# Context attention and the routing behind it as one software pipeline, a reordered last phase, and a gated expert run in loops of four tiles

## The diff under test

- Attention and routing of layer 2 become one phase of 22 steps without a loop. Step s works the scores of block s, the update of x of block s-2, the routing of block s-3 and the scatters of block s-4. The softmax inverse is no longer multiplied into the probabilities; the update of x does it, with the inverse as its scalar operand. The output bias is added to x by GpSimd ahead of that, and one of the two normalisations is computed by ScalarE, with a shift that GpSimd computes.
- In the last phase the order of the operations in a step changes on TensorE, ScalarE and VectorE, the probabilities have two buffers, and the mask's matmul stands apart from the scores'.
- In the gated run TensorE and VectorE loop over four tiles instead of two, and TensorE reads the expert's number between the two halves of the gate and up projections instead of right before the down projection.

The class JointNorm is moved, and how far its second block runs behind becomes an argument:

```diff
+class JointNorm:
...
+    def __init__(self, nc, ph, sem, res, behind):
...
+    def blocks(self, s):
+
+        return ([(s + 3, 0)] if s + 3 < NB else []) + ([(s - self.behind, TB)] if 0 <= s - self.behind < NB else [])
...
+    def power(self, pool, s):
+
+        c = self.columns(s)
+        pool.wait_ge(self.var_done, s + 4)
+        after(pool, self.front_done, at_most(s + 3))
+        after(pool, self.back_done, at_most(s - self.behind))
+        pool.tensor_tensor(self.rstd[:, c], self.var[:, c], self.res.minus_half[:, c], ALU.pow).then_inc(self.rstd_done, 1)
+        pool.wait_ge(self.rstd_done, s + 4)
+        pool.tensor_tensor(self.shift[:, c], self.moments[:, c, 0], self.rstd[:, c], ALU.mult).then_inc(self.product_done, 1)
+        pool.wait_ge(self.product_done, s + 4)
+        pool.tensor_scalar(self.shift[:, c], self.shift[:, c], -1.0, None, ALU.mult).then_inc(self.shift_done, 1)
...
+    def normalise(self, act, s, i, first, xhat, free_sem, free_count):
+
+        act.wait_ge(self.shift_done, s + 3)
+        after(act, free_sem, free_count)
+        for t in range(TB):
+            xt = self.res.x[:, bass.ds(i * TB + t, 1), :].rearrange("p a d -> p (a d)")
+            op = act.activation(xhat[:, t, :], xt, ACT.Identity, bias=self.shift[:, first + t:first + t + 1],
+                                scale=self.rstd[:, first + t:first + t + 1])
+        op.then_inc(self.back_done if first else self.front_done, 1)
+
+    def normalise_here(self, dve, s, i, xhat):
+
+        dve.wait_ge(self.rstd_done, s + 3)
+        for t in range(TB):
+            xt = self.res.x[:, bass.ds(i * TB + t, 1), :].rearrange("p a d -> p (a d)")
+            op = dve.tensor_scalar(xhat[:, t, 0:D], xt, self.moments[:, TB + t, 0:1], self.rstd[:, TB + t:TB + t + 1], ALU.subtract, ALU.mult)
+        op.then_inc(self.back_done, 1)
```

The joined phase (the bodies of the operations not shown are those of before under new names):

```diff
+def attend_and_route(nc, res, sem, routed, weights):
...
+            b_out = res.row("L2_xattn_b_out").unsqueeze(1).to_broadcast([P, TB, D])
+
+            def add_bias(i):
+                pool.wait_ge(ln.front_done, i + 1)
+                xb = res.x[:, tiles(i), :]
+                pool.tensor_tensor(xb, xb, b_out, ALU.add).then_inc(shifted, 1)
+
             def step(s, q, h):
-                if peeled(s) + 2 < NB and q % 2 == 0:
-                    ln.power(pool, h * 2 + q // 2 + 1)
-                if isinstance(s, int) and s == 3:
+                if 0 <= s + 1 < NB:
+                    add_bias(s + 1)
+                if -3 < s < NB + 2:
+                    ln.power(pool, s)
+                if s == 4:
                     dp.blank_rows(pool)
-                dp.scatter(pool, s, q, rows)
-            run_fours(pool, step, NB)
+                if 4 <= s:
+                    dp.scatter(pool, s - 4, q, rows)
+
+            run_steps(step, -2, NB + 4)
             for q in range(4):
                 pool.wait_ge(dp.scattered[q], dp.scatters() * NB // 4)
 
...
             def step(s, q, h):
-                if peeled(s) + 1 < NB:
-                    route(s + 1, (q + 1) % 4)
-                dp.ranks(pe, s, bank_k)
-
-            route(0, 0)
-            run_fours(pe, step, NB)
+                if 1 <= s <= NB:
+                    turn_prob(s - 1, (q + 1) % 2)
+                if 2 <= s < NB + 2:
+                    project(s - 2)
+                if 3 <= s:
+                    turn_back(s - 3, (q + 1) % 4)
+                if 0 <= s + 1 < NB:
+                    scores(s + 1, (q + 1) % 2, h * 2 + (q + 1) // 2)
+                if 3 <= s:
+                    route(s - 3)
+                if 1 <= s <= NB:
+                    attend(s - 1, (q + 1) % 2, h * 2 + (q - 1) // 2)
+                if 0 <= s + 2 < NB:
+                    turn_front(s + 2)
+                if 3 <= s:
+                    dp.ranks(pe, s - 3, bank_k)
+
+            run_steps(step, -2, NB + 3)
...
             def step(s, q, h):
-                if peeled(s) + 1 < NB:
-                    turned(s + 1)
-                exponentials(s)
-                if isinstance(s, int) and s == NB - 4:
+                if 0 <= s < NB:
+                    exponentials(s, q % 2)
+                if 3 <= s:
+                    turned_back(s - 3)
+                if 1 <= s <= NB:
+                    turned_prob(s - 1)
+                if 0 <= s - 6 < E2:
+                    split(s - 6)
+                if 0 <= s + 2 < NB:
+                    ln.normalise(act, s, s + 2, 0, xhat, xT_ps, s + 2)
+                if 1 <= s <= NB:
+                    attention(s - 1)
...
+            def inverses(i, q):
+                dve.wait_ge(exp_done, i + 1)
+                after(dve, x_done, i - 3)
+                dve.reciprocal(inv[:, q, :], total[:, :]).then_inc(inv_done, 1)
+
+            def residual(i, q):
+                dve.wait_ge(out_ps, i + 1)
+                dve.wait_ge(shifted, i + 1)
+                dve.wait_ge(inv_done, i + 1)
+                for t in range(TB):
+                    xt = res.x[:, bass.ds(i * TB + t, 1), :].rearrange("p a d -> p (a d)")
+                    op = dve.scalar_tensor_tensor(out=xt, in0=bank_o[:, bass.ts(t, P)], scalar=inv[:, q, t:t + 1], in1=xt,
+                                                  op0=ALU.mult, op1=ALU.add)
+                op.then_inc(x_done, 1)
...
             def step(s, q, h):
-                n = peeled(s)
-                route(s)
-                shares(s)
-                dp.place(dve, s, q, bank_k)
-                if n == NB - 1:
+                attending, routing, placing = 0 <= s < NB, 3 <= s < NB + 3, 4 <= s
+                if attending:
+                    maximum(s)
+                if placing:
+                    dp.place_rows(dve, s - 4, bank_k)
+                if routing:
+                    after(dve, eT_ps, s - 6)
+                    after(dve, dp.scattered[(q + 1) % 4], dp.scatters() * ((s - 3) // 4))
+                    ln.normalise_here(dve, s, s - 3, rows[:, 0, (q + 1) % 4, :, :])
+                if placing:
+                    dp.place_picked(dve, s - 4)
+                if 2 <= s < NB + 2:
+                    residual(s - 2, (q + 2) % 4)
+                if placing:
+                    share(s - 4)
+                if 2 <= s < NB + 2:
+                    dve.wait_ge(x_done, s - 1)
+                if s > -3:
+                    ln.statistics(dve, s)
+                if placing:
+                    dp.place_sum(dve, s - 4)
+                if s > -3:
+                    ln.aggregate(dve, s)
+                if placing:
+                    dp.place_index(dve, s - 4, q)
+                if s == NB + 3:
                     dp.count_tiles(dve)
                     dp.make_tables(dve, past[:, :], skipped[:, :])
-                if n + 2 < NB:
-                    normalise(s + 2, (q + 2) % 4, h + (q >= 2))
-                if n + 3 < NB and q % 2 == 1:
-                    ln.statistics(dve, s + 3, h * 2 + q // 2 + 2)
-                if not isinstance(s, int):
-                    one = bass.ds(s - 4, 1)
-                    dve.wait_ge(split_hi, s - 3)
-                    dve.tensor_tensor(w1_lo[:, one, :], w1_raw[:, one, :], w1_hi[:, one, :].bitcast(F32), ALU.subtract).then_inc(split_done, 1)
+                if routing:
+                    logit(s - 3)
+                if s > -3:
+                    ln.variance(dve, s)
+                if routing:
+                    tops(s - 3)
+                if 0 <= s - 7 < E2:
+                    split(s - 7)
+                if routing:
+                    indices(s - 3)
+                    negative_top(s - 3)
+                    first_index(s - 3)
+                if attending:
+                    inverses(s, q)
+                if routing:
+                    choose(s - 3)
+                if 2 <= s < NB + 2:
+                    dp.mark(dve, s - 2, (q + 2) % 4, (s - 2) // 4, rows)
 
             dp.setup(dve)
-            dp.mark(dve, 0, 0, 0, rows)
...
 PHASES = [phase_gated_cross_attention, phase_swiglu_experts, phase_sigmoid_and_quantised,
-          phase_attention_projected_out, phase_best_expert, phase_masked_attention_and_affine]
+          phase_attention_and_best_expert, phase_masked_attention_and_affine]
```

The last phase (TensorE, ScalarE, VectorE):

```diff
             def step(s, q, h):
+                if 1 <= s <= NB:
+                    turn_prob(s - 1, (q + 1) % 2)
+                if 4 <= s:
+                    expert(s - 4)
                 if 0 <= s + 1 < NB:
                     queries(s + 1)
                 if 1 <= s <= NB:
-                    turn_prob(s - 1)
-                if 4 <= s:
-                    expert(s - 4)
-                if 1 <= s <= NB:
                     attend(s - 1, (q + 1) % 2, h * 2 + (q - 1) // 2)
-                if 0 <= s + 1 < NB:
-                    scores(s + 1, (q + 1) % 2, h * 2 + (q + 1) // 2)
                 if 2 <= s < NB + 2:
                     turn_back(s - 2, (q + 2) % 4)
                 if 0 <= s + 2 < NB:
                     turn_front(s + 2)
```

(133 more changed lines are left out.)

490 lines of the change are left out of this document (141 added, 349 removed).

## What the kernel has to compute

```python
# layer 0, ffn: a shared expert and the 2 best of 7 routed SwiGLU experts (hidden 512)
h = silu(x @ w_gate[e]) * (x @ w_up[e]);  y = h @ w_down[e]
# layer 2, xattn: layernorm, attention over the context within one batch element, output projection
q = layernorm(x);  p = softmax(q @ ctx.T / sqrt(128));  x = x + (p @ ctx) @ W_out.T + b_out
# layer 2, ffn: the best one of 8 experts (hidden 256), scaled by its softmax share
n = layernorm(x);  logits = n @ Wr + br;  e = argmax(logits);  share = softmax(logits)[e]
x = x + share * expert(e, n)
# layer 3: masked attention over the context, then for each token the best of 16 pairs of scale and bias
```

## The kernel as it stood

| | |
|---|---|
| time, median of 3 runs | 1858.67 us (1856.76 to 1860.1) |
| profiled execution | 1857.85 us, span 1856.0 us |
| mean granted TensorE clock | 0.841 of full speed |
| busy share of the span | PE 77%, DVE 67%, ACT 46%, POOL 42% |
| attention of layer 2: first score maximum to last update of x | 1209.8 to 1309.7 us |
| routing of layer 2: setup to last scatter | 1310.6 to 1428.7 us |
| last phase | about 1625 to 1856 us |

### Its profile

How to read it: one execution, slowest core, us unless ns; L and a number is a source line. 1 busy time by engine, 2 the same in 40 slices (tenths; PEclk the granted TensorE clock), 3 DMA queues, 4 the chain that set the end, 5 groups by cost and what they waited for, 6 DMA issues and landing times. The chain is left out here.

```text
span 1856.0 us, 36693 instructions
## 1 busy us (share of the span) xinstructions
PE 1425.4 (77%) x9246; PEld 1168.5 (63%) x9247; DVE 1237.2 (67%) x4353; ACT 853.7 (46%) x2159; POOL 779.9 (42%) x896
## 2 busy tenths in 40 slices
PE   4999978998899999995965556478542886578886
PEld 3888857776899999993642333367432665355554
DVE  3888877776455555547977888778775554446655
ACT  2777733332344444331327888645222232446553
POOL 1222136766244444441129999511465566111110
PEclk9999989999899999997985666589555999668785
DMA  6111001113211111113410000022211222212210
GB/s 227 41 40 40 17 17 43 43 42 82 75 51 53 51 53 51 50 47 114 127 34 1 1 0 0 6 89 87 102 36 58 70 74 61 81 57 75 69 58 29
DMA packets 95265, 104.40 MB, mean 56 GB/s; under 512 B 12756, under 2 KB 70758, under 8 KB 94280
## 3 DMA queue, kind: packets, MB, share of 16 engines
q1 hardware_dynamic: 78512, 67.66, 12.6%
q0 software_dynamic: 12928, 26.67, 4.1%
q10 hardware_dynamic: 3736, 9.07, 1.4%
HBM read 69.73 MB, written 33.62 MB: 56 GB/s over the span
## 5 line engine op out<-in xcount | busy, mean ns | idle before, releaser
L2201 POOL DMA_INDIRECT routed_back<-i_result,i_dest x140 | 136.3, 974 | 216.0 <-ACT i_result L2298 192.6
L2333 DVE TENSOR_TENSOR norm_rows<-norm_rows,i_bank_u 128x512 f32<-128x512 f32 x140 | 96.3, 688 | 159.7 <-ACT norm_rows L2289 159.7
L1684 POOL DMA_INDIRECT routed_rows_in<-norm_rows,f_row_slot x128 | 127.2, 993 | 66.8 <-issue 66.8
L2263 PE MATMUL i_bank_y<-down_sb,norm_rows 128*128 x1120 | 140.0, 279 | 2.1 <-issue 0.7
L2263 PEld LDWEIGHTS i_bank_y<-down_sb,norm_rows 128*128 128x128 f32 x1120 | 130.3, 192 | 9.9 <-issue 9.4
L2289 ACT ACTIVATE norm_rows<-i_bank_g 128x512 f32<-128x512 f32 x140 | 83.7, 598 | 113.7 <-PE i_bank_u L2252 113.7
L1149 POOL TENSOR_TENSOR d_ln_rstd<-d_ln_var,minus_half 128x8 f32<-128x8 f32 (+1 forms) x20 | 28.3, 1416 | 219.6 <-DVE d_ln_var L1141 208.0
L2252 PE MATMUL i_bank_g<-i_x_hi,i_mine 128*128 128x256 f32 x560 | 113.8, 296 | 2.5 <-DVE i_x_lo L2321 2.5
L2252 PE MATMUL i_bank_u<-i_x_hi,i_mine 128*128 128x256 f32 x560 | 107.7, 285 | 0.0
L1933 ACT ACTIVATE f_silu<-f_bank_g 128x512 f32<-128x512 f32 x64 | 38.2, 597 | 125.3 <-PE f_bank_u L1870 120.1
L2328 DVE CAST i_mine<-f_parts 128x2048 fp32r x70 | 85.7, 1225 | 9.3 <-PEq L1828 9.1
(11 more groups left out here) (414 smaller groups left out, 4548.4 us busy)
## 6 DMA issues: line engine op xcount, KB each, us to landing
i_rows<-routed_rows_in SPq DMA_DIRECT2D x70, 130.0 KB
b_returned_y<-routed_back SPq DMA_DIRECT2D x32, 256.0 KB, 3.5
j_rows<-routed_rows_in SPq DMA_DIRECT2D x72, 64.5 KB
x_sb<-in_x SPq DMA_DIRECT2D x16, 256.0 KB, 2.7
a_ctxT<-in_ctxT SPq DMA_DIRECT2D x16, 256.0 KB, 2.7
b_ctxT<-in_ctxT SPq DMA_DIRECT2D x16, 256.0 KB
c_ctxT<-in_ctxT SPq DMA_DIRECT2D x16, 256.0 KB, 2.7
c_ctx<-in_ctx SPq DMA_DIRECT2D x16, 256.0 KB, 2.8
```

The source lines that it names most:

```text
L1684: pool.indirect_dma_start(out=self.r.rows_in, out_offset=bass.IndirectOffsetOnAxis(ap=index, axis=0), in_=rows[:, c, p, t, :], in_offset=N ...
L2201: pool.indirect_dma_start(out=routed.back, out_offset=bass.IndirectOffsetOnAxis(ap=dest[:, q, a, 0:1], axis=0), in_=result[:, q % 2, a, :] ...
L2263: op = pe.matmul(bank_y[p][:, bass.ts(a, D)], hid[:, p, c // 2, c % 2, bass.ts(a, P)], down[:, bass.ds(e, 1), c, :].rearrange("p a d -> p ...
L2333: dve.tensor_tensor(hid[:, p, k, :, :], silu[:, k, :, :], bank_u[k][:, :].rearrange("p (a n) -> p a n", a=2), ALU.mult)\
```

## Forecast, written ahead of the run

VectorE was taken to bound layer 2's attention, waits its routing, TensorE the gated run, a circle of waits the last phase. 1858.7 - 39 - 37 - 6 = 1777 us, put at 1783 for longer circles; range 1750 to 1822.

## On the chip

Run time went down by 5.9%.

The changed kernel took 1748.91 us (median of 4, 1746.02 to 1757.77), against 1859.38 us for the kernel before beside it (1856.76 to 1862.1): a ratio of 0.9414, 95% interval 0.9376 to 0.9452. That is 110 us less. The profiled execution took 1746.96 us, with a span of 1745.1 us and a mean granted TensorE clock of 0.870 (0.841 before).

What follows compares the result with a forecast made beforehand.

Steps and rivals of the forecast that it cites:

- The terms of the forecast: Whole kernel: 39 us less in layer 2's joined attention and routing, 37 in the last phase, 6 in the gated run.
- The term: Joined attention and routing of layer 2: 9.5 us a step with waits, 185 us for the phase, 39 us less.
- 37 us were forecast: Last phase: two probability buffers and the new order remove the exponentials' wait; 2.5 us over 15 steps, 37 us less.
- The step failed that named what closes the steps afterwards: Last phase: update, statistics, GpSimd's power, normalisation and turned probabilities then close the circle, about 11.5 to 12.5 us.
- the circle of the prediction: Last phase: waits through update, statistics, GpSimd's power, normalisation and turned probabilities, about 11.5 to 12.5 us a step.
- 6 us were forecast: Gated run: earlier read and half as many loop ends save 6 of 9.4 us idle at the down projection's weight load.
- The 6 us that the prediction added for circles that might turn out longer: Whole kernel: likeliest time put at 1783 us instead of the summed 1777, since one of the circles may turn out longer.
- The way to slower: Joined phase: TensorE keeps half clock, 13 us a step, about 235 us; last phase loses 12; kernel about 1876 us.

## Afterwards

### Why the time came out 110 us lower, and where the prediction was right or short

The main cause is twofold. Attention and routing of layer 2, 225.6 us as two phases, take 175.0 us as one pipeline: the work of the two now runs at the same time, with VectorE busy 140.8 and GpSimd 120.6 of 175.0 us, where it was 169.0 and 90.0 of 225.6, and VectorE has less of it; with that phase alone changed the kernel ran at 0.9725 of the time before. And the last phase, 280.4 us, takes 232.1, because ScalarE's exponentials no longer wait for the transposes of the block before; with only that phase put back the time returned from 1749 to 1797 us, and a second buffer for the probabilities, added to that kernel alone, brought it to 1747 us. The gated run gave 7.9 us.

The terms of the forecast came to 82 us, and the stretches to 110.8: 11.6 us more in the joined phase, 11.3 more in the last, 1.9 more in the gated run, 3.1 in a phase that had no term, and 0.9 elsewhere.

- **The joined phase.** The prediction had about 8.2 us of VectorE and 8.9 of GpSimd in a step, 9.5 us a step with waits, and 185 us for the phase, 39 less. That GpSimd would bind held: the steps are 9.1 us apart, which is GpSimd's own add, power, small operations and four scatters with the gaps ahead of them, and it waited 1.1 us for VectorE in ten steps. The term was mis-sized. It counted 13 full steps, 124 us, and 61 us of filling, draining and setup; with 13 steps of 9.1, 118 us, there are 57 for the rest, together 175.0, so 50.6 less instead of 39. VectorE's 8.2 us came near the 8.4 that it was busy by luck: its own work was 7.3 us, so the change took off 3.1 us and not 2.2, and 1.1 us were time in which GpSimd's bias add held it.
- **What of it is overlap.** The prediction didn't part the lighter VectorE from the overlap. With 2.0 us a step of VectorE work put back, of the 3.1 that the change took off, the phase took 193.2 us. So the lighter VectorE gave at least 18.2 of the 50.6 us. The other 32.4 are the overlap, with up to 10.6 us of VectorE work that wasn't put back (it was busy 158.3 us there and 169.0 before).
- **The bias on GpSimd.** The prediction took the add of 1.27 us as GpSimd's load alone. As such it counts in full, since GpSimd closes the steps: with the add done by VectorE in 0.68 us the joined steps took 8.1 us instead of 9.1, the phase 163.5 us instead of 175.0, and the kernel ran at 0.9359. This piece of the change costs 11 us in the form that it has. What the prediction missed is that the add also stops VectorE: during it a tensor_scalar or a cast of 0.17 us lasted up to 1.79 us, 1.1 us a step in all. What that hold costs by itself no run shows; as long as GpSimd's own 9.1 us close the step, it can be little. The Trainium skill, page "SBUF — State Buffer", section "SBUF: two separate sides", says that VectorE and GpSimd share one pair of ports under an exclusive lock, which VectorE needs in its two-port modes or with two SBUF inputs, and that whichever operation starts first has it for its whole length. The trace agrees for this add in that the held operations ended with it, within 0.05 us. It differs in who has the pair: in its records the held tensor_scalar starts up to 0.5 us ahead of the add. It differs also for GpSimd's power, 1.67 us on 128x8, beside which VectorE's tensor_scalar, cast and copy took 0.14 to 0.18 us. In both the measurement decides.
- **The last phase: the wait.** The prediction said that a single buffer of probabilities made the exponentials wait 1.99 us, and that two buffers and the new order take that out. The wait is gone, but the two edits aren't parts of one gain: each gives all of it. The new order with one buffer took 1748.59 us, the old order with two buffers 1746.72 us, neither of them 1796.61 us.
- **The last phase: the size.** 37 us were forecast, from 2.5 us a step. Between the first and the last score maximum 37.7 us were saved. That this is the forecast figure is partly luck, as the 2.5 us were the distance to a circle of waits that isn't the one that closes the steps (next point). The 11.7 us saved behind the last maximum, where the pipeline drains, were missing in the sum.
- **The last phase: the circle.** The step failed that named what closes the steps afterwards. It had update, statistics, GpSimd's power, normalisation and turned probabilities, 11.5 to 12.5 us. The steps are mostly 12.5 to 12.9 us, but the chain runs through SyncE's queue: the load of the returned rows stands behind the store of the result, and VectorE adds those rows first in its step, with waits of up to 3.6 us. With the load one step earlier the last phase took 214.0 us instead of 232.1 and the kernel ran at 0.9272. Only then does the chain run through statistics, GpSimd's power and the normalisation, in steps of 9.9 us. So the circle of the prediction is there, shorter than it had it, and stood behind a longer one that it had overlooked.
- **The gated run.** 6 us were forecast, from 9.4 us of idle time ahead of the down projection's weight load and from fewer loop ends. The idle time fell from 9.9 to 0.4 us and the run from 361.2 to 353.3 us. How much the early read and how much the longer loop gave wasn't tried apart.
- **Terms that the sum lacked.** 3.1 us went in the phase ahead of the joined one, whose end no longer normalises a block for attention; whether that is the reason wasn't tried. The 6 us that the prediction added for circles that might turn out longer went the wrong way.
- **The way to slower** had TensorE at the half clock through the joined steps. The granted clock there was 0.86 and GpSimd, not TensorE, closed the steps.

### What to carry to other kernels

Two phases that wait between engines are worth joining where each engine's work of both together stays well below the sum of the two step times: here 6.0 and 7.1 us a block became 9.1. When a wait is taken out of a pipeline, follow the chain of waits to the next circle at once, through the DMA queue too: here a load stood behind a store in one queue and so behind the store's data, and moving it was worth 18 us of the last phase. Before an elementwise operation is moved to GpSimd, add up GpSimd's own step and look at what VectorE runs beside it: here GpSimd became the limit, and the add moved back was worth 11 us. And put back as much work as a change took off before you call the rest overlap: here 2.0 us a step went back where 3.1 had gone.

### What the runs showed of the hardware that was not expected

- GpSimd's 128x512 add with two SBUF inputs (1.27 us) held VectorE's tensor_scalar and cast, 0.17 us alone, for up to 1.79 us, but not its statistics (1.61 us for eight beside it, 1.64 without it), their aggregation (0.64 us for eight either way) or a small tensor_reduce (0.17 us either way). The held operation could start up to 0.5 us ahead of the add by the records. Its power on 128x8 (1.67 us) held none of them.
- TensorE's granted clock in the joined steps was 0.86 on average, with TensorE busy 69.0 of 90 us; with the bias on VectorE and steps of 8.1 us it was 0.94, with TensorE busy 64.6 of 80 us.
- In the gated run a register read right before the matmuls that use its value went with 9.4 us of idle time ahead of the weight loads over 70 tiles, 0.13 us a tile. Read half a tile's projections earlier, and in loops of four tiles, it was 0.2 us in all.
